# One negation of the row maxima per attention tile step instead of two

## The chip, the cores and the metric

The kernel runs on one core of a Trainium2 chip. The metric is the time of one execution on the device, in microseconds (us). Engines are named as in the profile: PE is TensorE (PEld its weight loads), DVE is VectorE, ACT is ScalarE, POOL is GpSimd, SP issues the DMAs.

## The reference

The input is 8 x 1024 tokens of 512 channels. It is normalized, goes through windowed attention of 16 heads and through a mixture of 32 experts, and both results are added to it. Only the attention is touched:

```python
xn = _layernorm(x, axis=-1)
q = (xn @ Wq.T + bq).reshape(b, H, s, D)      # k and v likewise; H = 16, D = 32, s = 1024
mask = (j >= i - W_SIZE) & (j < i + W_SIZE)   # W_SIZE = 128
scores = jnp.where(mask, qk, 0.0) * scale
probs = jax.nn.softmax(scores, axis=-1)
out = jnp.einsum('bhij,bhjd->bhid', probs, v)
```

A score outside of the window is zero, not minus infinity, so it still has a weight, exp(-maximum). The softmax needs the maximum of each row of scores, negated and scaled, as the bias of the exponential.

## The kernel before

All engines run long streams of instructions, written out in order by hand, one function per engine (`tensor`, `scalar`, `vector`, `gpsimd`, `sync`). Semaphores order them between engines; nothing is scheduled otherwise.

**Attention** (from some 50 to 1700 us) runs over NQ = 32 blocks q of 256 tokens, which are four heads' worth of rows (QH = 4), and within a block over NT = 8 tile steps T; s = 8q + T counts 256 of them. A tile step handles 128 rows of queries for each of the four heads against a window of three tiles of keys (128x384), two at T = 0 and 7 (128x256). `step(s)` of each engine makes what belongs to s + 1 up to the exponentials, and what comes after them for s:

- PE: `scores(s+1, 0)` and `(s+1, 1)` (L481), then up to two projections of the next block's q, k or v (L400, L397; at T = 0 to 3 two, at 5 and 6 one, at 4 and 7 none; at T = 7 x is transposed instead, L383), then `turn_probs(s, 0)`, the transposes of four heads' probabilities (L495), which wait for the fourth exponential of s; then `scores(s+1, 2)` and `(s+1, 3)`, `turn_probs(s, 1)`, `weigh(s-1)` (L514), small work (`misc`) and `turn_probs(s, 2)`. A score product waits for the mask of the score two before it, since there are two banks.
- DVE: `mask_scores` (L995) multiplies the scores of a head with the mask, writes `prob` and the row maximum. `negate(s, pair)` (L1007) makes `neg_max` = -scale x `row_max` for two of the four heads. Between the two masks of pair 0 and those of pair 1 stand `far_weigh` (L972 to L981, at T = 1 and 5), `take_x` (L865, T = 7), `choose` (T = 2), `negate(s+1, 0)`, `take_proj` (L880, L876) and small work (the expert slots at T = 4, L917 to L940). Behind pair 1's masks stand `negate(s+1, 1)`, parts of the next normalization (L842) and `take_turn` (L1017), the copy of the transposes 1.
- ACT: `take_x` (L655), `take_proj` (L670), `take_turn(s, 0)` (L710), then `exps(s+1, 0)` and `exps(s+1, 1)` (L720): each waits for its pair's negation and takes two exponentials, each of a whole row of scores with its sum. Behind pair 1 comes `e_out` (L723), then `copy_att` (L700), `take_turn(s, 2)`.
- POOL: `copy_q` (L1269) spreads the next block's queries, four copies of 2 us per block; also `add_res` (L1220), `fill_slots` (L1228), `norm_rows` (L1248) and `late_add` (L1277).

**The experts** follow, from about 1700 us to the end.

Of the kernel before, what the change touches and what calls it, by code (L numbers as in the profile page):

```python
# [6 lines left out]
ALU = mybir.AluOpType  # L7
ACT = mybir.ActivationFunctionType
# [37 lines left out]
def build(nc, x, Wq, bq, Wk, bk, Wv, bv, w_router, w_gate, w_up, w_down, out):  # L46
# [11 lines left out]
    QH = 4  # L58
# [6 lines left out]
    NS = NQ * NT  # L65
# [8 lines left out]
    SCALE = float(D) ** -0.5  # L74
# [14 lines left out]
    def window(T):  # L89
        first = max(T - 1, 0)  # L90
        return first, min(T + 2, NT) - first
# [4 lines left out]
    def chunk_of(q, T, n):  # L96
        if q + 1 < NQ and CHUNKS[T][n]:
            what, f = CHUNKS[T][n]
            return what, q + 1, f
        return None  # L100
# [22 lines left out]
    for s in range(NS):  # L123
        q, T = divmod(s, NT)
# [28 lines left out]
    with ExitStack() as ctx:  # L153
        tallies = []

        def sem(name, events, by=1, parts=1):
            tallies.append(Tally(ctx.enter_context(nc.semaphore(name)), events, by, parts))
            return tallies[-1]
# [21 lines left out]
        def sb1(name, shape, dt=F32):  # L180
            return sb(name, shape, dt, c1)
# [15 lines left out]
        row_max = sb1("row_max", [P, 2, NT, QH])  # L197
# [31 lines left out]
        neg_max = sb1("neg_max", [P, 2, NT, QH])  # L229
        e_out = sb1("e_out", [P, 2, NT, QH])  # L230
# [33 lines left out]
        per_s = [(s,) for s in range(NS)]  # L264
# [46 lines left out]

        scored = sem("scored", per_sg)
        masked = sem("masked", per_sg)
        negated = sem("negated", [(s, pair) for s in range(NS) for pair in range(2)])
        exped = sem("exped", per_sg)
        out_exped = sem("out_exped", per_s)
        turned = sem("turned", [(j,) for j in turn_order])
# [324 lines left out]
        def scalar(e):  # L642
# [5 lines left out]
            def take_x(tt):  # L648
                j = tt % TPQ
                bank = proj_place["x", tt] % 2  # L650
                e.wait_ge(*x_turned.at(tt))
                if tt >= TPQ and j == 0:
                    e.wait_ge(*projected.at(("v", tt // TPQ - 1, TPQ - 1)))
                    e.wait_ge(*misc_made.at(("products", tt // TPQ - 1)))
                e.activation(xt[:, 0, :, j * P:(j + 1) * P], p_proj[:, bank, :].rearrange("p (k t) -> p k t", k=KT),  # L655
                             ACT.Copy).then_inc(*x_hi.one(tt))

            def take_proj(job):
                what, q, f = job
                if what == "v":  # L660
                    return
                which = "qk".index(what)
                half = f // 2
                e.wait_ge(*projected.at(job))
                if f % 2 == 0:
                    if what == "k":
                        e.wait_ge(*q_in[half].at(q))
                    elif q:
                        e.wait_ge(*k_in[(q - 1) % 2][half].at(q - 1))
                e.activation(stage[:, 0, f, :], p_proj[:, proj_place[job] % 2, 0:QT], ACT.Identity,  # L670
                             bias=bias[:, which, f:f + 1]).then_inc(*proj_hi.one(job))

            def choose(q):
                e.wait_ge(*route.at("ntop", q))
                if q:
                    e.wait_ge(*route.at("gate", q - 1))
                for t in range(TPQ):
                    a = e.activation(expl[:, t], logit[:, t, :], ACT.Exp, bias=ntop[:, t:t + 1],
                                     accum_out=expsum[:, t:t + 1])
                a.then_inc(*route_exp.one(q))  # L680
# [28 lines left out]
                    e.wait_ge(*weighed.at(turn_order[n - PR][0]))  # L709
                e.activation(probT[:, n % PR, :], p_turn[:, n % 2, :], ACT.Copy).then_inc(*copied_act.one((s, jj)))  # L710

            def exps(s, pair):
                if s >= NS:
                    return
                q, T = divmod(s, NT)
                w = window(T)[1] * P
                e.wait_ge(*negated.at(s, pair))
                for g in (2 * pair, 2 * pair + 1):
                    row = prob[:, (s * QH + g) % SR, 0:w]
                    e.activation(row, row, ACT.Exp, bias=neg_max[:, q % 2, T, g:g + 1], scale=SCALE,  # L720
                                 accum_out=row_sum[:, q % 2, T, g:g + 1]).then_inc(*exped.one(s, g))
                if pair == 1:
                    e.activation(e_out[:, q % 2, T, :], neg_max[:, q % 2, T, :],  # L723
                                 ACT.Exp).then_inc(*out_exped.one(s))

            def step(s):
                q, T = divmod(s, NT)
                turns = T == NT - 1 and q + 2 < NQ
                if turns:
                    take_x((q + 2) * TPQ)  # L730
                if T == 2 and q + 1 < NQ:
                    choose(q + 1)
                if chunk_of(q, T, 0):
                    take_proj(chunk_of(q, T, 0))
                take_misc(misc_of(s, 0))
                if turns:
                    take_x((q + 2) * TPQ + 1)
                if chunk_of(q, T, 1):
                    take_proj(chunk_of(q, T, 1))
                take_turn(s, 0)  # L740
                exps(s + 1, 0)
                exps(s + 1, 1)
                copy_att(misc_of(s, 1))
                take_turn(s, 2)
                take_misc(misc_of(s, 1))
# [39 lines left out]
            for tt in range(TPQ, 2 * TPQ):  # L785
                take_x(tt)
            choose(0)
            exps(0, 0)
            exps(0, 1)
            for s in range(NS):  # L790
                step(s)
            for t in phase_end:
# [22 lines left out]
        def vector(e):  # L815
# [138 lines left out]
            def take_misc(job):  # L954
                if job is None:
                    return
                if job[0] in ("route", "place", "sums", "finish"):
                    {"route": take_route, "place": take_place, "sums": take_sums,
                     "finish": take_finish}[job[0]](*job[1:])
# [23 lines left out]
            def mask_scores(s, g):  # L983
                if s >= NS:
                    return
                q, T = divmod(s, NT)
                n = s * QH + g
                w = window(T)[1] * TT
                m_lo = 0 if T else TT
                e.wait_ge(*scored.at(s, g))  # L990
                if s >= 2 and g == 0:
                    e.wait_ge(*turned.at((s - 2, window((s - 2) % NT)[1] - 1)))
                if g == 0 and T == 0 and q >= 2:
                    e.wait_ge(*normed.at(q - 2, 1))
                e.tensor_tensor_reduce(  # L995
                    prob[:, n % SR, 0:CH * w].rearrange("p (t c) -> p c t", c=CH),
                    p_score[:, n % 2, 0:CH * w].rearrange("p (c t) -> p c t", c=CH),
                    mask[:, :, m_lo:m_lo + w], 1.0, 0.0, ALU.mult, ALU.max,
                    row_max[:, q % 2, T, g:g + 1]).then_inc(*masked.one(s, g))

            def negate(s, pair):
                if s >= NS:
                    return
                q, T = divmod(s, NT)
                two = slice(2 * pair, 2 * pair + 2)
                e.wait_ge(*masked.at(s, 2 * pair + 1))
                e.tensor_scalar(neg_max[:, q % 2, T, two], row_max[:, q % 2, T, two], -SCALE, None,  # L1007
                                ALU.mult).then_inc(*negated.one(s, pair))

            def take_turn(s):  # L1010
                if (s, 1) not in turn_place:
# [7 lines left out]
            def step(s):  # L1019
                q, T = divmod(s, NT)  # L1020
                turns = T == NT - 1 and q + 2 < NQ
                mask_scores(s + 1, 0)
                mask_scores(s + 1, 1)
                if T == 1 and 0 < q <= NQ:
                    far_weigh(q - 1, 1)
                if T == 5 and q < NQ:
                    far_weigh(q, 0)
                if turns:
                    take_x((q + 2) * TPQ)
                if T == 2 and q + 1 < NQ:  # L1030
                    choose(q + 1)
                negate(s + 1, 0)
                if chunk_of(q, T, 0):
                    take_proj(chunk_of(q, T, 0))
                take_misc(misc_of(s, 0))
                mask_scores(s + 1, 2)
                mask_scores(s + 1, 3)
                if turns:
                    take_x((q + 2) * TPQ + 1)
                if chunk_of(q, T, 1):  # L1040
                    take_proj(chunk_of(q, T, 1))
                negate(s + 1, 1)
                norms(q, T)
                take_turn(s)
                take_misc(misc_of(s, 1))
# [76 lines left out]
            choose(0)  # L1122
            take_place(0)
            e.wait_ge(*table_clear.at(0))
            for pair in range(2):
                mask_scores(0, 2 * pair)
                mask_scores(0, 2 * pair + 1)
                negate(0, pair)
            for s in range(NS - 1):
                step(s)  # L1130
                if s == NS - 3:
# [451 lines left out]
```

## Time and profile before

| | us |
|---|---|
| median of 3 runs (2491.46 to 2506.52) | 2500.03 |
| the profiled execution | 2495.89 |
| its span, from first to last instruction | 2494.0 |
| PE busy | 2307.0 (93%) |
| DVE busy | 1896.7 (76%) |
| ACT busy | 1427.1 (57%) |
| POOL busy | 1152.1 (46%) |
| L720 ACT exponentials, 1024 | 593.3 |
| mean granted TensorE clock | 0.986 |

A busy share is a mean over attention and experts, which have different limits. The span is what the rows' clock runs over; the execution's own time is 1.9 us longer.

### The profile page before, as it was taken

The page shows a single profiled execution, that of the slowest core. Times are in us where ns is not written, and L with a number is a line of the kernel's source. Part 1 is how long each engine was busy: PE and PEld are TensorE (multiplying, and loading weights), DVE is VectorE, ACT ScalarE, POOL GpSimd, SP SyncE. Part 2 cuts the span into 40 slices and gives each one's busy share as a digit, 9 for nine tenths or more (in the row PEclk, how much of TensorE's full clock was granted, in tenths as well). Part 3 has the DMA queues.
Part 4 walks back from the last instruction along what each step waited for, and adds up shares of the span by engine and source line. Part 5 has one row for each costly group of instructions (what it writes and reads, how often), then busy time and mean ns, then how long its engine had stood idle before and what let it go on. Part 6 is the DMA issues. An engine that isn't in the chain of part 4 may idle for free.

```text
span 2494.0 us, 54705 instructions
## 1 busy us (share of the span) xinstructions
PE 2307.0 (93%) x19764; PEld 2010.7 (81%) x19764; DVE 1896.7 (76%) x5079; ACT 1427.1 (57%) x3790; POOL 1152.1 (46%) x1309
## 2 busy tenths in 40 slices
PE   5999999999999989998999998987999999999998
PEld 4887778877878778877787877876889889898897
DVE  5899988998898988989888899885555555545553
ACT  2666666666666666666666666674344444444442
POOL 3233432444333343344334335225766666666663
PEclk9999999999999999999999999998999999999999
DMA  6444754665565565466446557455656556566561
GB/s 176 110 114 118 195 136 103 158 176 127 124 183 117 128 194 123 110 158 182 119 122 184 116 132 208 95 141 200 214 193 208 189 194 218 179 205 204 184 212 54
DMA packets 359117, 393.02 MB, mean 158 GB/s; under 512 B 170686, under 2 KB 236350, under 8 KB 356800
## 3 DMA queue, kind: packets, MB, share of 16 engines
q1 hardware_dynamic: 336832, 339.30, 49.4%
q0 software_dynamic: 22016, 50.24, 6.1%
q8 instruction: 157, 2.57, 0.4%
q14 instruction: 112, 0.92, 0.1%
HBM read 196.50 MB, written 105.01 MB: 121 GB/s over the span
## 4 chain that ended last, share of the span: by engine, by line
PE 59%; DVE 25%; issue 5%; DMA 3%; SPq 3%; ACT 2%; POOL 2%; DVEq 0%; POOLq 0%; ACTq 0%
DVE prob L995 13%; PE p_proj L400 11%; PE p_score L579 9%; PE p_turn L579 9%; PE p_proj L599 7%; PE p_turn L495 6%; PE p_att L599 3%; PE p_score L481 3%; DVE neg_max L1007 3%; PE p_proj L397 3%; PE p_att L514 3%; PE p_misc L436 2%; SPq L1393 2%; DVE den L975 2%; PE p_misc L558 2%
## 5 line engine op out<-in xcount | busy, mean ns | idle before, releaser
L720 ACT ACTIVATE prob<-prob,neg_max 128x384 f32<-128x384 f32 (+1 forms) x1024 | 593.3, 582 | 242.4 <-DVE neg_max L1007 237.9
L995 DVE CUSTOM_DVE_ANT_0 prob<-p_score,mask 128x384 f32<-128x384 f32 x768 | 575.1, 823 | 91.6 <-PE p_score L481 91.2
L495 PE MATMUL p_turn<-ident,prob 128*128 128x128 f32 x2816 | 438.0, 278 | 63.3 <-ACT prob L720 62.9
L495 PEld LDWEIGHTS p_turn<-ident,prob 128*128 128x128 f32 x2816 | 331.7, 142 | 108.1 <-ACT prob L720 75.9
L400 PE MATMUL p_proj<-xt,wt 128*128 128x256 f32 x3072 | 389.8, 282 | 6.5 <-DVE wt L858 1.9
L400 PEld LDWEIGHTS p_proj<-xt,wt 128*128 128x128 f32 x3072 | 380.4, 190 | 14.7 <-DVE xt L865 10.1
L481 PE MATMUL p_score<-ks,qn 96*128 96x384 f32 (+1 forms) x1024 | 326.5, 384 | 62.2 <-DVE row_max L995 44.3
L1248 POOL TENSOR_TENSOR ao<-far_e,rden 128x128 f32<-128x128 f32 x256 | 94.3, 400 | 584.6 <-DVE far_e L952 584.6
L710 ACT ACTIVATE probT<-p_turn 128x512 f32<-128x512 f32 x448 | 261.9, 585 | 107.2 <-PE p_turn L495 106.0
L579 PE MATMUL p_score<-xe,wsplit 128*128 128x320 f32 x1536 | 254.4, 315 | 3.9 <-DVE hid L1075 2.7
L481 PEld LDWEIGHTS p_score<-ks,qn 96*128 96x128 f32 x1024 | 164.6, 192 | 109.1 <-DVE row_max L995 85.7
L1269 POOL CAST qn<-q_land 96x1024 fp32r<-96x1024 f32 x128 | 251.7, 1988 | 0.0
L755 ACT ACTIVATE wsplit<-wraw 128x2048 fp32r<-128x2048 f32 x96 | 180.0, 1908 | 119.0 <-PE p_att L599 118.4
L579 PE MATMUL p_turn<-xe,wsplit 128*128 128x320 f32 x1536 | 246.9, 310 | 0.0
L579 PEld LDWEIGHTS p_score<-xe,wsplit 128*128 128x128 f32 x1536 | 232.7, 191 | 8.7 <-DVE hid L1075 3.0
L579 PEld LDWEIGHTS p_turn<-xe,wsplit 128*128 128x128 f32 x1536 | 231.4, 188 | 0.0
L1319 POOL TENSOR_TENSOR wsplit<-wraw,wsplit 128x2048 fp32r<-128x2048 f32 x32 | 156.7, 4896 | 131.3 <-ACT wsplit L755 131.3
L773 ACT ACTIVATE hparts<-hid 128x320 fp32r<-128x320 f32 x128 | 60.4, 472 | 269.4 <-DVE hid L1075 269.4
L514 PE MATMUL p_att<-probT,vn 128*32 128x128 f32 x5632 | 208.8, 279 | 0.0
L1059 DVE TENSOR_TENSOR wsplit<-wraw,wsplit 128x2048 fp32r<-128x2048 f32 x64 | 147.4, 2303 | 77.9 <-ACT wsplit L755 77.9
L720 ACT ACTIVATION_READ_ACCUMULATOR prob<-prob,neg_max 128x1 f32 x1024 | 193.2, 189 | 0.0
L397 PE MATMUL p_proj<-wt,xt 128*128 128x512 f32 x768 | 189.6, 395 | 3.2 <-DVE wt L858 3.2
(135 smaller groups left out, 3905.6 us busy)
## 6 DMA issues: line engine op xcount, KB each, us to landing
q_land<-stage SPq DMA_DIRECT2D x512, 64.0 KB, 2.0
ks<-stage SPq DMA_DIRECT2D x512, 64.0 KB, 2.1
wraw<-in_L_ffn_w_gate SPq DMA_DIRECT2D x32, 1024.0 KB, 5.7
wraw<-in_L_ffn_w_up SPq DMA_DIRECT2D x32, 1024.0 KB, 6.6
wraw<-in_L_ffn_w_down SPq DMA_DIRECT2D x32, 1024.0 KB, 5.2
res<-in_L_attn_x SPq DMA_DIRECT2D x64, 256.0 KB, 4.6
sum_rows<-res SPq DMA_DIRECT2D x64, 256.0 KB, 2.6
xn_rows<-xn SPq DMA_DIRECT2D x64, 256.0 KB, 2.9
```

The costliest lines, as they stand in the source:

```text
L397: m = e.matmul(p_proj[:, r, :], xt[:, a, k, f * P:(f + 1) * P], wt[:, 2, b, k, :], start=i == 0, stop=i == len(terms) - 1)
L400: m = e.matmul(p_proj[:, r, 0:QT], wt[:, which, a, k, f * P:(f + 1) * P], xt[:, b, k, :], start=i == 0, stop=i == len(terms) - 1)
L481: e.matmul(p_score[:, n % 2, 0:nj * P], qn[:, row + T * TT:row + (T + 1) * TT, :].rearrange("p t c -> p (t c)"), ks[q % 2][:, :, row + fir ...
L495: m = e.transpose(p_turn[:, n % 2, g * P:(g + 1) * P], prob[:, (s * QH + g) % SR, jj * P:(jj + 1) * P], ident[:])
L514: m = e.matmul(p_att[g * D:(g + 1) * D, (T % 4) * P:(T % 4 + 1) * P], vn[:, q % 2, first + jj, g * D:(g + 1) * D], probT[:, turn_place[s, ...
L579: m = e.matmul(bank[:, r, 0:CAP], wsplit[:, i % RS, a, k, f * P:(f + 1) * P], xe[:, e_ % 2, b, k, :], start=j == 0, stop=j == len(terms) - 1)
L599: m = e.matmul(ybank[n % 3][0:w, :], hparts[:, a, f, r * P:r * P + w], wsplit[:, i % RS, b, f, :], start=j == 0, stop=j == len(terms) - 1)
L710: e.activation(probT[:, n % PR, :], p_turn[:, n % 2, :], ACT.Copy).then_inc(*copied_act.one((s, jj)))
L720: e.activation(row, row, ACT.Exp, bias=neg_max[:, q % 2, T, g:g + 1], scale=SCALE, accum_out=row_sum[:, q % 2, T, g:g + 1]).then_inc(*expe ...
L755: e.activation(wsplit[:, i % RS, 0], wraw[:, i % RW], ACT.Copy).then_inc(*w_hi.one(i))
L995: e.tensor_tensor_reduce(prob[:, n % SR, 0:CH * w].rearrange("p (t c) -> p c t", c=CH), p_score[:, n % 2, 0:CH * w].rearrange("p (c t) -> ...
L1269: e.tensor_copy(dst[:, :, j * w:(j + 1) * w, :], src[:, :, j * w:(j + 1) * w, :]).then_inc(*q_spread.one(q, j))
```

## The change

`negate` runs once per tile step, behind the fourth mask, and makes all four columns of `neg_max`. `exps` waits once and takes four exponentials in a row. The order of everything else on each engine stays. The semaphore `negated` counts steps instead of pairs.

```diff
-        negated = sem("negated", [(s, pair) for s in range(NS) for pair in range(2)])
+        negated = sem("negated", per_s)
...
-            def exps(s, pair):
+            def exps(s):
...
-                e.wait_ge(*negated.at(s, pair))
-                for g in (2 * pair, 2 * pair + 1):
+                e.wait_ge(*negated.at(s))
+                for g in range(QH):
                     row = prob[:, (s * QH + g) % SR, 0:w]
                     e.activation(row, row, ACT.Exp, bias=neg_max[:, q % 2, T, g:g + 1], scale=SCALE,
                                  accum_out=row_sum[:, q % 2, T, g:g + 1]).then_inc(*exped.one(s, g))
-                if pair == 1:
-                    e.activation(e_out[:, q % 2, T, :], neg_max[:, q % 2, T, :],
-                                 ACT.Exp).then_inc(*out_exped.one(s))
+                e.activation(e_out[:, q % 2, T, :], neg_max[:, q % 2, T, :],
+                             ACT.Exp).then_inc(*out_exped.one(s))
...
-                exps(s + 1, 0)
-                exps(s + 1, 1)
+                exps(s + 1)
...
-            def negate(s, pair):
+            def negate(s):
...
-                two = slice(2 * pair, 2 * pair + 2)
-                e.wait_ge(*masked.at(s, 2 * pair + 1))
-                e.tensor_scalar(neg_max[:, q % 2, T, two], row_max[:, q % 2, T, two], -SCALE, None,
-                                ALU.mult).then_inc(*negated.one(s, pair))
+                e.wait_ge(*masked.at(s, QH - 1))
+                e.tensor_scalar(neg_max[:, q % 2, T, :], row_max[:, q % 2, T, :], -SCALE, None,
+                                ALU.mult).then_inc(*negated.one(s))
...
-                negate(s + 1, 0)
                 if chunk_of(q, T, 0):
                     take_proj(chunk_of(q, T, 0))
...
-                negate(s + 1, 1)
+                negate(s + 1)
```

The first step, ahead of the loop, is changed in the same way.

## Rows read from the trace of the kernel before

**Rows 1.** Busy time and count of each engine, from 100 to 1500 us.

```profile
100.00:1500.00 1400.00, 1292.67 (x12806) 1112.25 (x12806) 1255.12 (x3853) 921.05 (x2822) 541.55 (x811) 0.99 0.56 141
```

**Rows 2.** Waits, 100 to 1500 us: total us, times, longest.

```profile
PE p_turn L495 <- ACT prob L720: 50.7, 51, 1.4
```

**Rows 3.** Timeline, T=7 into T=0: start, us, instruction, [idle before <- releaser].

```profile
825.47 5.85 POOL L1269 CAST qn<-q_land 96x1024 fp32r<-96x1024 f32 x3
...
827.53 1.90 DVE L1007 TENSOR_SCALAR neg_max<-row_max 128x2 f32<-128x2 f32 x1
...
829.47 0.51 ACT L720 ACTIVATE prob<-prob,neg_max 128x256 f32<-128x256 f32 x1 [1.61 <-DVE neg_max L1007]
...
829.97 0.49 ACT L720 ACTIVATE prob<-prob,neg_max 128x256 f32<-128x256 f32 x1
...
830.61 0.66 PE L495 MATMUL p_turn<-ident,prob 128*128 128x128 f32 x4 [1.19 <-ACT prob L720]
...
831.65 0.69 DVE L865 TENSOR_TENSOR xt<-p_proj,xt 128x512 fp32r<-128x512 f32 x1 [0.67 <-ACT xt L655]
...
832.26 0.16 DVE L1007 TENSOR_SCALAR neg_max<-row_max 128x2 f32<-128x2 f32 x1
832.32 0.59 DVE L995 CUSTOM_DVE_ANT_1 prob<-p_score,mask 128x256 f32<-128x256 f32 x1
...
833.96 3.10 PE L400 MATMUL p_proj<-xt,wt 128*128 128x256 f32 x24
...
834.52 0.50 ACT L720 ACTIVATE prob<-prob,neg_max 128x256 f32<-128x256 f32 x1
...
837.81 0.60 PE L495 MATMUL p_turn<-ident,prob 128*128 128x128 f32 x4
```

**Rows 4.** Timeline of the same block, around T=4.

```profile
858.80 0.81 DVE L995 CUSTOM_DVE_ANT_0 prob<-p_score,mask 128x384 f32<-128x384 f32 x1 [1.14 <-PE p_score L481]
...
860.74 0.61 ACT L720 ACTIVATE prob<-prob,neg_max 128x384 f32<-128x384 f32 x1 [0.25 <-DVE neg_max L1007]
...
862.10 0.65 PE L495 MATMUL p_turn<-ident,prob 128*128 128x128 f32 x4 [0.85 <-ACT prob L720]
...
862.33 0.81 DVE L995 CUSTOM_DVE_ANT_0 prob<-p_score,mask 128x384 f32<-128x384 f32 x1
...
863.26 0.17 DVE L917 TENSOR_TENSOR seen<-seen,onehot 128x32 bf16<-128x32 bf16 x1
...
864.30 0.79 DVE L995 CUSTOM_DVE_ANT_0 prob<-p_score,mask 128x384 f32<-128x384 f32 x1
...
866.24 2.96 PE L397 MATMUL p_proj<-wt,xt 128*128 128x512 f32 x12
```

**Rows 5.** Timeline of the same block, T=5 and T=6.

```profile
865.17 1.03 POOL L1228 DMA_INDIRECT slot_table<-id_gate,slot_of  x1 [2.66 <-DVE id_gate L940]
...
868.73 1.98 POOL L1269 CAST qn<-q_land 96x1024 fp32r<-96x1024 f32 x1
...
868.96 1.80 DVE L975 TENSOR_TENSOR den<-n_out,e_out 128x16 f32<-128x16 f32 x1
...
870.79 0.17 DVE L978 TENSOR_TENSOR den<-den,row_sum 128x16 f32<-128x16 f32 x1
...
872.65 0.39 PE L481 MATMUL p_score<-ks,qn 96*128 96x256 f32 x1 [0.41 <-DVE row_max L995]
...
873.32 0.39 PE L481 MATMUL p_score<-ks,qn 96*128 96x256 f32 x1 [0.28 <-DVE row_max L995]
...
874.12 0.61 ACT L720 ACTIVATE prob<-prob,neg_max 128x384 f32<-128x384 f32 x1
...
876.35 0.60 PE L495 MATMUL p_turn<-ident,prob 128*128 128x128 f32 x4
```

**Rows 6.** Waits in the last block, 1655 to 1693 us.

```profile
PE p_turn L495 <- ACT prob L720: 4.9, 5, 2.0
```

**Rows 7.** Negations as a group, 100 to 1500 us: busy, mean ns, idle before.

```profile
L1007 DVE TENSOR_SCALAR neg_max<-row_max 128x2 f32<-128x2 f32 x435 | 148.6, 342 | 7.4
```

More of the change, by code:

```diff
@@ L787, in scalar @@
             choose(0)
-            exps(0, 0)
-            exps(0, 1)
+            exps(0)
             for s in range(NS):
@@ L1124, in vector @@
             e.wait_ge(*table_clear.at(0))
[L1125 to L1128, printed above, removed]
+            for g in range(QH):
+                mask_scores(0, g)
+            negate(0)
             for s in range(NS - 1):
```

## The prediction

> **What bounds the kernel now.** I read the profile from the whole to the one place. By the stages, between 100 and 1500 us TensorE is busy 1293 of 1400 us and VectorE 1255 [rows 1]: no spare engine to speak of, and neither is the bound everywhere. The stretch from 50 to 1692 us is attention, 32 blocks of 8 tile steps; most blocks take 50.7 us, every fourth some 54 us. The waits say where ScalarE comes in: TensorE's transposes of the probabilities wait for its exponentials, 50.7 us in 51 times [rows 2]. The timeline of an ordinary block (829 to 880 us) then shows that those 51 sit in two places. I call a tile step by its T, 0 to 7; its scores are masked, negated and exponentiated while the program is in step T-1, its transposes come in step T.
>
> At T=7, negation 1 is issued at 827.53, while GpSimd copies qn (three copies from 825.47), and is not through before 829.4; the last two exponentials follow at 829.47 and 829.97, TensorE has idled 1.19 us and starts the transposes at 830.61 [rows 3]. At T=4 TensorE idles 0.85 us, until 862.10 [rows 4]. 28 waits of 0.85 us make 24; the other 23, in 27 blocks, have 27 us, 1.17 each. In the other six steps the last exponential is done well ahead: at T=6, a tight one, it ends at 874.73 and the transposes start at 876.35 [rows 5]. That is 1.6 us to spare; the roomiest, T=0, ends at 835.02 and starts at 837.81, 2.8 to spare [rows 3], and the other four lie between.
>
> From T=7's transposes the path goes on through ScalarE's split of x and VectorE's half of it (it waits 0.67 us for ScalarE), then the mask at 832.32, and TensorE's projections at 833.96, which run with no idle to speak of until T=4 [rows 3, 4].
>
> **What the change does, and its price.** Removed: one of two VectorE negations in each of 256 steps. Added: the first two exponentials of a step now wait for the fourth mask. One negation reads four columns instead of two. The trace has none of that width; its two-column form takes 0.16 us and an operation on 16 columns 0.17 [rows 3, 5]; four columns lie between, and I take no difference.
>
> *ScalarE.* Today the first pair runs ahead of negation 1, the second right behind it. After: all four behind it. The last exponential ends later by one pair: at T=4 by two of 128x384, 0.61 each, 1.21 us; at T=7 by two of 128x256, 0.50 each, 1.00 [rows 3, 4]. Queued behind them on ScalarE are the exponential of the far score, the copy of the previous step's third transposes, and, behind T=7, both copies of x, all later by as much.
>
> *T=0 to 3, 5, 6.* The 1.2 us fit in the 1.6 to 2.8 us that TensorE arrives later [rows 5]. Cost nothing; with that cover gone each would cost up to 1.2 us per block. Beside them stands ScalarE's first half of a projection, which VectorE needs; at T=1 it comes behind four exponentials and a copy of attention and has least to spare. I cost it at nothing too, and a tenth or two per block lies inside A's range below.
>
> *T=4.* The transposes move from 862.10 to 863.3. The scores behind them are ready some 0.9 us later (the transposes, partly overlapped, and 0.4 for a score product [rows 5]), so the third mask of T=5 can start at about 864.2; it starts at 864.30 now [rows 4]. So VectorE loses nothing. TensorE has no more wait of 0.21 us inside the step, so it leaves for the next projection 1.0 us late, 867.2 for 866.24. But in T=6's scores it waits 0.41 and 0.28 us for the masks [rows 5]; 0.3 us are left at most. VectorE does not see these either: between them stands its wait of 1.8 us at 868.96 for GpSimd's copy of qn, begun at 868.73 [rows 5]. I cost T=4 at nothing; if neither wait took it, it would be 1.0 us in each block.
>
> *T=7.* Here nothing hides it. +1.00 us.
>
> *VectorE's gain.* A removed negation gives 0.06 us where VectorE goes on at once (832.26 to 832.32), about 0.15 where it also waited for the maximum (862.33 + 0.81 = 863.14, the end of the mask, to 863.26, and masks in a row start a little ahead of each other's end) [rows 3, 4]. Most steps don't keep it: at T=4 VectorE then waits 1.14 us for scores [rows 4]. Two places do. At T=5 everything behind the negation comes 0.15 earlier: the slots, GpSimd's two scatters from 865.17, its copies, and with them the end of the negation at T=7 [rows 4, 5]. And at T=0 the mask follows the split of x directly, 0.07. Neither is below nothing; 0 and 0.17 are the ends.
>
> The Trainium skill bears on the long negation. The page "SBUF — State Buffer", section "Who interferes with whom", has the shared port pair of VectorE and GpSimd as a lock: who starts first holds it for the whole instruction. The 1.90 us at 827.53 and the 1.80 at 868.96, both ending with a copy, agree.
>
> *Sum per ordinary block:* 1.00 - 0.15 - 0.07 = +0.78 us. 23 of some 27 blocks in the stretch end with TensorE waiting for these exponentials; over 31 block boundaries that is 26. 26 x 0.78 = 20.3. The five other boundaries (long blocks, where TensorE waits for keys) only get VectorE's 0.15: -0.8.
>
> *The last block* has no projections to fill TensorE; there it waits for exponentials 5 times in 38 us [rows 6]. Each pays 1.0 to 1.2 us, less where VectorE's queue catches up: 5 x 1.2 = 6 at most, 1 at least; I take 4.5. The expert stage, from about 1700 us on, has none of these instructions and only starts later.
>
> Total 20.3 - 0.8 + 4.5 = +24 us. The profiled execution took 2495.9 us (span 2494.0), so 2519.9 of its kind; it is 4.1 us below the median of the runs shown, 2500.0, against which I forecast **2524 us**. Half a per cent, 12.5 us, is about what a measurement can tell here from no change.
>
> **Rivals.**
>
> *A. Forecast: T=7's second pair is on the path.* 55%. Its own range is 2512 to 2540.
>
> *B. No measurable change.* The price at T=7 is eaten: VectorE's gains carry everywhere (0.15 in each of 256 steps would be 38 us), or the boundary's delay is made up by a wait that I don't see between T=0 and T=4. For it: VectorE is 90% busy [rows 1]. Against: TensorE shows no wait there that a later start would shorten, but for some 0.2 us for the far part. With a third of VectorE's gain, 13 us, carried beyond mine: 2511. With 0.4 us more made up per boundary, 10 us: 2514. Together 2501. 18%.
>
> *C. Faster: the negation at T=7 slips in ahead of the copy.* The first of the three copies ends near 827.4 (5.85 / 3 = 1.95 after 825.47), the negation is issued at 827.53 [rows 3], so it misses by 0.1 us. Were it issued ahead of that second copy it would take 0.2, the four exponentials would start at 827.7 and end at 829.7 instead of 830.47: 0.8 us earlier than now, all of it in TensorE's 1.19 us of idle. 26 x (0.8 + 0.07) = 23 us less: 2477. It decides at 0.1 us. Against it: by my sum the copies move 0.15 the other way, and the fourth mask waits for TensorE's projection, 0.1 later after T=4. The skill's "SBUF — State Buffer", same section, says that issue order decides who blocks; by that rule this is what a shift of 0.1 us would do. 8%.
>
> *D. T=4 counts too.* Neither of the two waits takes the 1.0 us: 31 x 1.0 more, 2555; with the 0.3 us left over per block, 2533. It decides where TensorE is over 1.7 us late, past the end of VectorE's wait. 14%.
>
> *E. The waits on GpSimd are what the removed negations mostly cost.* Negations take 148.6 us in 435 [rows 7]; at 0.16 each they'd be 70, so 79 us are waits, and some 47 of these (1.74 in each of 27 blocks) belong to the negation at T=7, which stays. Up to 32 could go, but the long blocks where they lie end on late keys. All of it gained would be 2492. 5%.
>
> **How the numbers follow.** Faster by over 0.5%: C and half of E, 0.10. Same: B and the rest of E, 0.20. Slower: A and D, 0.70 with the roundings. The range for 8 in 10 takes A, B and the lower case of D: 2499 to 2548; C, D's full price and E's lie outside it.
>
> **What would show it.** After: ScalarE runs four exponentials in a row behind every negation; TensorE's wait at T=7 grows from 1.19 to about 2.0 us, at T=4 from 0.85 to about 2.05, and the waits for masks at T=5 disappear; the negation at T=7 still takes about 1.8 us; ordinary blocks take 51.5 us instead of 50.7; no wait for exponentials at T=0 to 3, 5, 6. I am wrong if the negation at T=7 is short (C), if blocks lengthen by 1.8 us (D), or if TensorE's wait at T=7 doesn't grow (B).

## The result and the profile after

| | before | after |
|---|---|---|
| median, us | 2497.71 (2491.46 to 2506.52, 4 runs) | 2540.41 (2536.02 to 2544.16, 4 runs) |
| ratio to before | | 1.0153 (95%: 1.0104 to 1.0203) |
| profiled span, us | 2494.0 | 2541.4 |
| DVE busy, us | 1896.7 | 1835.4 |
| TensorE waits for exponentials, 100 to 1500 us | 50.7 us, 51 times | 101.9 us, 53 times |
| mean granted clock | 0.986 | 0.958 |
| an ordinary block, us | 50.7 | 51.3, 52.0 or 54.1 |

The change makes the kernel slower by 1.5%, 38 us by the ratio and 43 us by the medians; the forecast was +24 and a range up to 2548. A block's length here and below is the time from its first mask to that of the next; ordinary are the blocks 2, 3, 6, 7 and so on to 27. The "long" blocks are every fourth one, 0, 4, 8 and so on.

The busy time of the engines from 100 to 1500 us, as in [rows 1]; behind the five engines stands the granted clock:

```profile
100.00:1500.00 1400.00, 1281.38 (x12452) 1117.22 (x12450) 1167.88 (x3526) 881.58 (x2748) 526.84 (x783) 0.95 0.54 137
```

The waits of the same stretch, as in [rows 2]:

```profile
PE p_turn L495 <- ACT prob L720: 101.9, 53, 2.6
```

And the negations, as in [rows 7]:

```profile
L1003 DVE TENSOR_SCALAR neg_max<-row_max 128x4 f32<-128x4 f32 x211 | 77.3, 366 | 3.1
```

VectorE does less (3526 instructions), and the number of waits for exponentials stays while their length doubles. The clock fell from 0.99 to 0.95. The mean of a negation is still 366 ns, so the one that stays has the waits.

The timeline of the ordinary block that ends at 847 us, T=7 into T=0, answers to [rows 3]:

```profile
842.54 5.83 POOL L1263 CAST qn<-q_land 96x1024 fp32r<-96x1024 f32 x3
...
844.61 1.91 DVE L1003 TENSOR_SCALAR neg_max<-row_max 128x4 f32<-128x4 f32 x1
...
846.55 0.51 ACT L720 ACTIVATE prob<-prob,neg_max 128x256 f32<-128x256 f32 x1 [2.60 <-DVE neg_max L1003]
...
848.04 0.49 ACT L720 ACTIVATE prob<-prob,neg_max 128x256 f32<-128x256 f32 x1
...
848.68 0.66 PE L495 MATMUL p_turn<-ident,prob 128*128 128x128 f32 x4 [2.18 <-ACT prob L720]
...
849.72 0.69 DVE L862 TENSOR_TENSOR xt<-p_proj,xt 128x512 fp32r<-128x512 f32 x1 [1.67 <-ACT xt L655]
...
850.33 0.59 DVE L992 CUSTOM_DVE_ANT_1 prob<-p_score,mask 128x256 f32<-128x256 f32 x1
...
851.83 0.16 DVE L1003 TENSOR_SCALAR neg_max<-row_max 128x4 f32<-128x4 f32 x1
...
852.59 3.14 PE L400 MATMUL p_proj<-xt,wt 128*128 128x256 f32 x24
```

One copy of GpSimd after another from 842.54; the negation issued into the second of them takes 1.91 us, as before; now four exponentials follow it, TensorE idles 2.18 us in place of 1.19, and VectorE waits 1.67 us in place of 0.67 for ScalarE's half of x. ScalarE takes up that half without an idle moment behind its exponentials, so the delay reaches VectorE through ScalarE's own queue, and TensorE's wait stands beside it: in the blocks where TensorE idles only some 1.5 us here, VectorE still waits 1.67. The third mask of T=0 follows the split of x directly: 0.61 us behind 849.72.

The same block around T=4, answering to [rows 4, 5]:

```profile
827.36 0.61 ACT L720 ACTIVATE prob<-prob,neg_max 128x384 f32<-128x384 f32 x1 [1.45 <-DVE neg_max L1003]
...
829.17 0.60 ACT L720 ACTIVATE prob<-prob,neg_max 128x384 f32<-128x384 f32 x1
...
829.63 0.16 DVE L914 TENSOR_TENSOR seen<-seen,onehot 128x32 bf16<-128x32 bf16 x1
...
829.92 0.66 PE L495 MATMUL p_turn<-ident,prob 128*128 128x128 f32 x4 [2.04 <-ACT prob L720]
...
830.78 0.82 DVE L992 CUSTOM_DVE_ANT_0 prob<-p_score,mask 128x384 f32<-128x384 f32 x1
...
833.51 2.96 PE L397 MATMUL p_proj<-wt,xt 128*128 128x512 f32 x12
...
835.53 1.66 DVE L972 TENSOR_TENSOR den<-n_out,e_out 128x16 f32<-128x16 f32 x1
...
839.27 0.80 PE L481 MATMUL p_score<-ks,qn 96*128 96x256 f32 x2
```

TensorE idles 2.04 us where it idled 0.85. The third mask of T=5 starts 0.86 us behind the transposes and TensorE leaves for the projection 3.59 us behind them; before it was 4.14, and the listed waits for masks in between are gone. VectorE's operation at 835.53 waits for GpSimd as before. At 839.27 the score products no longer wait 0.41 and 0.28 us.

What no row of before had is the clock. Three stretches of the same execution at T=7 and T=0 (behind the engines stand the clock, the share of DMA and GB/s): the idle one, the one behind it, the next:

```profile
846.50:848.60 2.10, 0.00 (x0) 0.00 (x0) 1.55 (x6) 2.05 (x9) 1.87 (x1) 1.00 0.66 144
849.50:853.00 3.50, 3.50 (x34) 2.71 (x33) 3.28 (x9) 2.13 (x7) 0.00 (x0) 0.51 0.43 65
853.00:856.00 3.00, 3.00 (x27) 3.00 (x27) 1.53 (x5) 1.67 (x8) 0.00 (x0) 1.00 0.00 0
```

and at T=4 and T=5 of another block, where the transposes start at 619.82 behind 2.05 us of idle:

```profile
618.00:620.50 2.50, 0.68 (x6) 0.69 (x7) 2.39 (x15) 2.34 (x8) 1.03 (x1) 1.00 0.43 96
620.50:628.00 7.50, 7.50 (x47) 6.05 (x47) 5.37 (x17) 4.16 (x12) 5.23 (x4) 0.54 0.57 178
628.00:631.00 3.00, 3.00 (x33) 2.48 (x35) 1.62 (x5) 0.60 (x1) 0.00 (x0) 1.00 0.95 208
```

The granted clock falls to 0.5 of full speed, 1.2 GHz of 2.4, about a microsecond behind each of these idle stretches, and comes back after some 3.4 or 6.8 us of work. I call such a stretch at the lower level a spell. Between 100 and 1500 us there are 28 with 137 us in all, 16 short and 12 long; before there were 5 with 21 us. 13 of the short ones stand behind a wait of about 2.17 us at T=7, and 11 of the long ones behind a wait of 2.03 to 2.57 us at T=4. An ordinary block takes 51.3 us without a spell (6 of 14), 52.0 with the short one at T=7 (3) and 54.1 with that one and a long one at T=4 (5), 52.5 in the mean. The Trainium skill, page "TensorE: Matmul & The Clock Gate", section "Part 1: The HAM clock gate", has two levels, set by how busy TensorE has been recently. The trace agrees: its granted clock is 0.5 or 1.0, and the lower level follows idle stretches.

### The profile page after: what moved, and what is told of

It reads as the page before. It is cut to its first block, busy times and chain, and to the rows that moved or that the text cites. A ratio compares the mean times of both kernels' runs of the same rounds, so it can differ in the third digit from the quotient of the medians.

```text
span 2541.4 us, 54449 instructions
## 1 busy us (share of the span) xinstructions
PE 2341.0 (92%) x19764; PEld 2056.2 (81%) x19764; DVE 1835.4 (72%) x4823; ACT 1408.0 (55%) x3790; POOL 1159.0 (46%) x1309
## 3 DMA queue, kind: packets, MB, share of 16 engines
q8 instruction: 157, 2.57, 0.4%
## 4 chain that ended last, share of the span: by engine, by line
PE 66%; DVE 18%; ACT 7%; issue 4%; SPq 3%; DMA 2%; POOL 1%; DVEq 0%; POOLq 0%; ACTq 0%
PE p_proj L400 10%; DVE prob L992 9%; PE p_turn L579 8%; PE p_score L579 8%; PE p_turn L495 8%; PE p_proj L599 7%; PE p_proj L397 6%; ACT prob L720 6%; PE p_score L481 4%; PE p_att L514 4%; PE p_att L599 3%; DVE neg_max L1003 3%; SPq L1387 2%; PE p_misc L436 2%; PE p_misc L558 2%
## 5 line engine op out<-in xcount | busy, mean ns | idle before, releaser
L495 PE MATMUL p_turn<-ident,prob 128*128 128x128 f32 x2816 | 455.4, 286 | 128.9 <-ACT prob L720 128.8
L495 PEld LDWEIGHTS p_turn<-ident,prob 128*128 128x128 f32 x2816 | 342.1, 146 | 177.0 <-ACT prob L720 142.9
L481 PE MATMUL p_score<-ks,qn 96*128 96x384 f32 (+1 forms) x1024 | 318.7, 388 | 12.7 <-DVE row_max L992 7.3
L514 PE MATMUL p_att<-probT,vn 128*32 128x128 f32 x5632 | 227.8, 297 | 0.0
L397 PE MATMUL p_proj<-wt,xt 128*128 128x512 f32 x768 | 206.1, 421 | 3.1 <-DVE wt L855 3.1
L514 PEld LDWEIGHTS p_att<-probT,vn 128*32 128x32 f32 x5632 | 151.2, 117 | 49.5 <-issue 47.5
```

The costliest lines, as they stand in the source:

```text
L397: m = e.matmul(p_proj[:, r, :], xt[:, a, k, f * P:(f + 1) * P], wt[:, 2, b, k, :], start=i == 0, stop=i == len(terms) - 1)
L481: e.matmul(p_score[:, n % 2, 0:nj * P], qn[:, row + T * TT:row + (T + 1) * TT, :].rearrange("p t c -> p (t c)"), ks[q % 2][:, :, row + fir ...
L495: m = e.transpose(p_turn[:, n % 2, g * P:(g + 1) * P], prob[:, (s * QH + g) % SR, jj * P:(jj + 1) * P], ident[:])
L514: m = e.matmul(p_att[g * D:(g + 1) * D, (T % 4) * P:(T % 4 + 1) * P], vn[:, q % 2, first + jj, g * D:(g + 1) * D], probT[:, turn_place[s, ...
```

## The experiments

**Two alone: lateness, and the removed negation.** The first run keeps both negations and makes all exponentials late; the second has one negation and keeps the first pair early, with a bias of zero.

```diff
-                e.wait_ge(*negated.at(s, pair))
+                e.wait_ge(*negated.at(s, 1))
```

> Both negations stay where they are before the change; only the two first exponentials of a step also wait for the second negation. Theory (the lateness of the exponentials is the whole price, the removed negation a small gain of some 0.22 us per block): 5 to 10 us slower than the change itself, so 47 to 52 us over the kernel before, with TensorE's waits at T=4 and T=7 of about 2 us and its granted clock down to 0.95 in attention. Rival (the four-column negation, or its place, costs): close to the kernel before, within 15 us.

Measured: 1.0246 (1.0229 to 1.0263), some 61 us slower; the clock in attention 0.95, TensorE's waits 98.4 us in 54. Lateness alone costs more than the whole change, by 23 us (16 by the medians) where I expected 5 to 10: the gain that it lacks is larger than I had it, as the next run shows. That run leaves out the subtraction of the maximum for two heads of four.

```diff
+    SPLIT = ()
...
-                e.wait_ge(*negated.at(s, pair))
+                e.wait_ge(*(negated.at(s, 1) if pair else masked.at(s, 1)))
...
-                    e.activation(row, row, ACT.Exp, bias=neg_max[:, q % 2, T, g:g + 1], scale=SCALE,
+                    e.activation(row, row, ACT.Exp, bias=neg_max[:, q % 2, T, g:g + 1] if pair else 0.0, scale=SCALE,
...
-                two = slice(2 * pair, 2 * pair + 2)
+                if s >= NS or (not pair and T not in SPLIT):
+                    return
+                two = slice(2 * pair, 2 * pair + 2) if T in SPLIT else slice(0, QH)
```

> One negation for four heads as in the change, but the first two exponentials of a step start as early as before, behind the second mask, with a bias of zero in place of the negated maximum (so for heads 0 and 1 the maximum is not subtracted). Theory: the gain of the removed negation alone, 5 to 10 us faster than the kernel before, clock as before (0.99 in attention). Rival (VectorE bounds attention): 0.15 us in each of 256 steps, 38 us faster.

Measured: 0.9917 (0.9891 to 0.9943), some 21 us faster where I had 5 to 10. The two runs together, +61 and -21, make 40, about the 38 to 43 of the change. Its waits:

```profile
PE p_turn L497 <- ACT prob L722: 50.8, 51, 1.5
```

They are those of before, so the gain comes from elsewhere. Ordinary blocks take 50.3 us, 0.4 less, and no more; but every fourth block takes 52.4 (mean of 7) in place of 53.7 and the one behind it 50.2 in place of 51.6. 14 blocks of those at 1.35 us are 19 us of the 29 by which the 31 blocks are shorter in this execution. Rival E, which I had at 5%, is this part: the waits of removed negations on GpSimd in and behind the long blocks. In the kernel before, the first negations of a step take 23 us beyond 0.16 each in these two kinds of block, nearly all of it in some that begin while a GpSimd instruction runs, and nothing beyond it in the ordinary ones. The second negations, which stay, then wait 9 us longer there than before, so 14 us of waits are gone; where the rest of the 19 comes from is not shown.

**One place at a time.** The change at all steps but T=4, then at all but T=7, written as an edit of the kernel before.

```diff
+    SPLIT = (4,)                  # (7,) in the second
...
-                for g in (2 * pair, 2 * pair + 1):
+                for g in (2 * pair, 2 * pair + 1) if T in SPLIT else range(QH):
...
-                two = slice(2 * pair, 2 * pair + 2)
+                if s >= NS or (not pair and T not in SPLIT):
+                    return
+                two = slice(2 * pair, 2 * pair + 2) if T in SPLIT else slice(0, QH)
```

> The change at every step but T=4, which keeps its two negations and pairs. Theory (TensorE's idle time at T=4, now 2 us, is what the clock falls after, 6.8 us at the lower level in 14 of 31 blocks): these spells go, and with them some 20 us of the 43, leaving about 20 to 25 over the kernel before. Rival (the clock falls for another reason, or T=4 is hidden in full): no different from the change, 40 us over.

> The change at every step but T=7, which keeps its two negations and pairs. Theory: the 1.0 us on the path at T=7 and the spells of 3.4 us behind it go, 26 x 0.78 = 20 us and some 10 to 15 of clock; what is left is T=4's spells and the last block: 5 to 20 us over the kernel before. Rival (T=7's delay is made up by later waits): 35 to 43 over.

Measured: 1.0043 (1.0026 to 1.0060) with T=4 in pairs, 1.0029 (1.0009 to 1.0048) with T=7 in pairs. The same stretch, first T=4 in pairs:

```profile
100.00:1500.00 1400.00, 1289.84 (x12687) 1113.56 (x12686) 1202.29 (x3628) 896.49 (x2797) 532.18 (x801) 0.98 0.55 139
```

then T=7:

```profile
100.00:1500.00 1400.00, 1305.63 (x12747) 1135.10 (x12747) 1182.98 (x3648) 900.50 (x2813) 539.31 (x808) 0.96 0.55 140
```

Each gives back 1.1 to 1.2%, about 30 us by the ratios. With T=4 in pairs ordinary blocks take 51.3 to 52.1 us, one of them 53.0, and none 54; 51.3 is also what a block without a spell takes in the change. So at full clock T=4 costs nothing, as forecast. Its idle time costs 2.1 us where a long spell falls behind it: 54.1 us for the 52.0 of a block that has the spell at T=7 alone. With T=7 in pairs a block without a spell takes 50.3 us (there are two), so T=7's late exponentials cost 1.0 us, as forecast; with a short spell at T=4 it takes 50.8 to 51.0, with a long one 52.4.

For T=4 in pairs I had expected 20 to 25 us over before; it was 11 (13 by the medians). Of the 25 us by which its blocks are shorter than the change's, 10.5 lie in the ordinary ones and 14 in the long ones and those behind them; what changed in these beside the spells is not shown. With T=7 in pairs it was 7, within my 5 to 20.

**Both places in pairs.**

```diff
+    SPLIT = (4, 7)
```

> The change at every step but T=4 and T=7, which keep two negations and pairs. Theory (the lateness costs only where TensorE has no slack): as fast as the run with one negation and early exponentials, ordinary blocks of 50.3 us and 15 to 25 us less than the kernel before, clock 0.98 to 0.99 in attention. Rival (prices at T=4 and T=7 don't add up, a third place costs): within 5 us of the kernel before, or slower.

Measured: 0.9896 (0.9876 to 0.9915), 26 us faster, ordinary blocks of 50.3 us. That is as fast as with early exponentials at every step, so nowhere else does the lateness cost. The two places together give back 2.6%, near the sum of 1.1 and 1.2.

**The clock by itself.** The change, with products that nobody reads in TensorE's two waits.

```diff
+                if T == 4 and q + 1 < NQ:
+                    r = proj_bank(("v", q + 1, 0))
+                    for _ in range(14):
+                        e.matmul(p_proj[:, r, 0:QT], wt[:, 0, 0, 0, 0:P], wt[:, 1, 0, 0, 0:QT], start=True, stop=True)
+                if T == 7 and q + 2 < NQ:
+                    for _ in range(14):
+                        e.matmul(p_att[:, 3 * P:4 * P], wt[:, 0, 0, 0, 0:P], wt[:, 1, 0, 0, 0:P], start=True,
+                                 stop=True, skip_group_check=True)
                 turn_probs(s, 0)
```

> The change, and on TensorE 14 products that nobody reads ahead of the first transposes at T=4 and at T=7 (1.5 to 1.8 us of work in waits of about 2 us). Theory (half of the loss is the clock that falls after these two idle stretches): no spells at the lower clock, granted clock 0.99 in attention, every ordinary block 51.3 us and 15 to 25 us faster than the change, so about 20 over the kernel before. Rival (the clock falls for another reason, the waits cost by themselves): as the change or slower, clock 0.95.

Measured: 1.0051 (1.0032 to 1.0071), with more work than the change and 29 us (of the medians) faster than it, where I had 15 to 25:

```profile
100.00:1500.00 1400.00, 1350.66 (x13499) 1186.94 (x13498) 1215.65 (x3618) 899.43 (x2807) 537.68 (x804) 1.00 0.55 140
```

Ordinary blocks take 51.4 us (mean of 14) and the clock is 1.00. Two thirds of the slowdown, 1.0 of 1.5%, is the clock, and it goes when TensorE is kept busy; what is left, the late exponentials less the gains, is 0.5%. VectorE's wait at T=7 stays although TensorE has work there, which again puts the delay on ScalarE's queue:

```profile
412.87 1.76 PE L542 MATMUL p_att<-wt 128*128 128x128 f32 x14
...
416.31 0.69 DVE L875 TENSOR_TENSOR xt<-p_proj,xt 128x512 fp32r<-128x512 f32 x1 [1.64 <-ACT xt L665]
```

**GpSimd's copy and the negation at T=7.** Rival C said that the negation misses being short by 0.1 us. Here the third copy of qn in a block waits for it; in the kernel before, in the change, with T=4 in pairs, and with T=4 and T=7 in pairs.

```diff
                     e.wait_ge(*scored.at((q - 1) * NT + 2 * j + 1, QH - 1))
+                if q and j == 2:
+                    e.wait_ge(*negated.at((q - 1) * NT + NT - 1, 1))
                 w = 2 * TT
```

> The kernel before with nothing but the wait on GpSimd: its third copy of qn in a block comes behind the second negation of T=7. Theory: the negation at T=7 takes 0.2 us and TensorE's wait there goes, 0.7 to 1.2 us per block, 20 to 35 us less than the kernel before; the first negation of T=0, which the change takes away, now meets a copy and gives some of it back. Rival (nothing of the gain is the wait's own, it needs the single negations): within 10 us of before.

> The change as it is, with GpSimd's third copy of qn waiting for the negation of T=7. Theory: the four exponentials at T=7 end 0.8 us ahead of where the second pair ends before the change, TensorE's wait there is under 0.5 us, the spells behind it are gone and only T=4's stay: 0 to 15 us less than the kernel before. Rival: as the change, 35 to 45 over.

> One negation at every step but T=4, with the wait on GpSimd. Theory (with the negation at T=7 short, four exponentials behind it just about fit): TensorE waits 0.2 to 0.6 us at T=7, no spells at the lower clock; ordinary blocks of 48.8 to 49.5 us, 35 to 55 us less than before, up to 15 slower than the run that also splits T=7. Rival (T=7 must stay in pairs): 20 us or more slower than that run.

> T=4 and T=7 in pairs as in the run with both split, and GpSimd's third copy of qn in a block waits for the negation of T=7. Theory (the negation at T=7 is short once it comes ahead of that copy, and TensorE's wait at T=7 hangs on it): negations at T=7 of 0.2 us, no wait for exponentials at T=7, another 0.8 to 1.2 us less per block, 40 to 60 us less than the kernel before. Rival (the copy only moves its wait to the next negation or past the next block's scores): within 10 us of the run without this wait.

| | ratio to before | 95% | median us | ordinary block |
|---|---|---|---|---|
| before, with the wait | 0.9928 | 0.9902 to 0.9953 | 2477.6 | 50.1 |
| the change, with it | 1.0020 | 1.0005 to 1.0035 | 2502.6 | 50.9 (median; 49.6 to 52.4) |
| T=4 in pairs, with it | 0.9847 | 0.9821 to 0.9872 | 2458.0 | 49.6 |
| T=4 and 7 in pairs, with it | 0.9729 | 0.9707 to 0.9750 | 2430.3 | 48.6 |

The kernel before with the wait, its timeline at T=7 and T=0:

```profile
405.02 0.17 DVE L1007 TENSOR_SCALAR neg_max<-row_max 128x2 f32<-128x2 f32 x1
...
405.32 3.97 POOL L1271 CAST qn<-q_land 96x1024 fp32r<-96x1024 f32 x2 [0.35 <-DVE neg_max L1007]
...
408.03 1.29 DVE L1007 TENSOR_SCALAR neg_max<-row_max 128x2 f32<-128x2 f32 x1
```

The negation at T=7 takes 0.17 us, the copies start behind it, and VectorE no longer waits for ScalarE's half of x; then the first negation of T=0, at 408.03, meets them and takes 1.29. T=4 and T=7 in pairs:

```profile
399.28 0.17 DVE L1009 TENSOR_SCALAR neg_max<-row_max 128x2 f32<-128x2 f32 x1
...
399.50 0.50 ACT L722 ACTIVATE prob<-prob,neg_max 128x256 f32<-128x256 f32 x1
399.59 4.00 POOL L1273 CAST qn<-q_land 96x1024 fp32r<-96x1024 f32 x2 [0.35 <-DVE neg_max L1009]
...
400.00 0.50 ACT L722 ACTIVATE prob<-prob,neg_max 128x256 f32<-128x256 f32 x1
...
403.78 0.16 DVE L1009 TENSOR_SCALAR neg_max<-row_max 128x4 f32<-128x4 f32 x1
```

There is no first negation at T=0 to meet the copies, and the one at 403.78 comes behind them. The last exponential of T=7 ends well ahead of TensorE, and the waits for exponentials are down to 31.7 us in 33. So the single negation is worth 1.5 us per ordinary block once the copy is out of the way, and 0.4 before. The best run gains 67 us where I had expected 40 to 60, the kernel before with the wait 18 by the ratio and 21 by the medians, at the lower end of my 20 to 35. The change with the wait on GpSimd stayed above before, where I had expected 0 to 15 us less: 26 spells with 113 us remain, 23 of them at T=4. There a block takes 49.6 us without a spell, 50.9 with a short one and 52.4 with a long one. With T=4 alone in pairs I had expected up to 15 us over the best run; it is 28, 1.0 us per block. TensorE waits only 0.44 us at T=7 there, as expected, but VectorE waits 0.96 us for ScalarE's half of x behind the four exponentials, and in the best run it does not:

```profile
405.10 0.69 DVE L867 TENSOR_TENSOR xt<-p_proj,xt 128x512 fp32r<-128x512 f32 x1 [0.96 <-ACT xt L657]
```

**The last block in pairs**, added to that fastest kernel:

```diff
+    def paired(s):
+        return s % NT in SPLIT or s >= NS - NT
```

> As the run with T=4 and T=7 in pairs and the wait on GpSimd, and the eight steps of the last block in pairs too, where TensorE has no projections to fill the wait. Theory: 3 to 8 us less than that run, 2422 to 2428 us. Rival (the last block hides it behind the first weights and tokens of the experts): no difference.

Measured: 0.9740 (0.9717 to 0.9762), 2432.9 us against 2430.3: no difference that the runs can tell, and not my 3 to 8 us less. Why the last block costs nothing is not shown. The fastest kernel is the one with T=4 and T=7 in pairs and the wait on GpSimd, 2.7% faster than before.

## Why the prediction was right, and where it was not

- **Slower, by the second pair at T=7.** The size was right, the path was not. TensorE's wait there was to grow from 1.19 to about 2.0 us and grew to 2.18 in the block shown (some 1.5 where the block before had a spell at T=4); T=7 in pairs gives back 1.0 us per block without a spell. But the prediction lets the path go on "From T=7's transposes" on TensorE. It runs from the exponentials through ScalarE's own queue to the split of x: VectorE's wait for it grows from 0.67 to 1.67 us, stays at 1.64 with the filler and at 0.96 where TensorE waits only 0.44. Both paths are 1.00 us later, so the sum did not suffer; the forecast for T=4 alone in pairs with the wait on GpSimd did.
- **T=4 costs nothing.** Right as a sum of durations, wrong as a cost. The wait of 2.05 us was forecast (2.04 measured), as was what would take it up: the waits for masks at 839.27. What I did not ask is what TensorE does in 2 us of idle: its clock falls. The waits that I named as cover hid the late start and not the slower products behind it; the long spell there adds 2.1 us to a block. The step that failed is "I cost T=4 at nothing", and with it the sum, which has no term for the clock; a short spell behind T=7 adds 0.7 us (52.0 for 51.3). With the filler the change costs +0.5%, without +1.5%.
- **VectorE's gain of 0.22 us per block.** Mis-sized, twice. In ordinary blocks it is about 0.4 (50.3 us for 50.7 with the negation alone removed). Counted from the third mask of T=4, the last exponential of T=7 ends at 22.37 us before and at 22.06 with the negation alone removed, 0.31 for my 0.15; in the change it ends at 23.10. An ordinary block without a spell is 0.6 us longer than before, for my +0.78. And in the long blocks and those behind them I gave the gain 0.15 or nothing, where the removed negations gave 1.35.
- **The last block.** 4.5 us forecast. With the filler the stretch from its first mask to the end is 842.2 us for 839.2, so 3.0; but this stretch is 839.0 and 841.5 in the two kernels with T=4 and T=7 in pairs, which are alike in it, so 3.0 is hardly clear of its spread. Putting the block in pairs gave nothing measurable.
- **The sum.** +24 against +43 by the medians. With the filler it is +13: my sum was 11 too high there, mostly by the long blocks, and about 29 short for the clock. Two misses of opposite sign made it look nearer than it was. That 2540 lies inside the range is in part luck: it is just past rival A's own 2512 to 2540, and the range reached 2548 for the lower case of D, a lateness of 0.3 us per block at T=4 that did not come.
- **Rival B** fell. **D** came true in the wrong way: ordinary blocks are 1.7 us longer in the mean, close to its sign of 1.8, yet by the clock and not by lateness. **C**'s mechanism is real, as the last runs show, but the change doesn't set it off: the negation is issued into the second copy as before. **E** is real in the long blocks.

## What to carry to other kernels

An instruction merged with its neighbour saves its own time and makes the first of its consumers wait for the last of its inputs; price that at each step by the slack of whoever waits there, on every engine that stands behind it in a queue, and merge only where there is some: here at six steps of eight, which turns +1.5% into -1.0%. A wait that grows on TensorE must be priced twice, once for what is late and once for the clock behind it, even where the lateness is hidden. And look which long instruction the surviving one lands in: moving GpSimd's copy behind the negation gave another 1.7%.

## What the runs showed of the hardware

- TensorE's granted clock went to its lower level, 1.2 GHz, behind idle stretches of about 2 us in a stream that is otherwise 92% busy, but not behind each. In the change each of the 13 waits of about 2.17 us at T=7 has a short spell behind it and none of those of some 1.5 us has; of the 26 waits of 2.03 to 2.57 us at T=4, 13 have one. With T=4 in pairs, 8 of the 14 waits at T=7 in ordinary blocks, all of 2.1 us or more, have none. What decides between them is not shown. Waits of 0.85 to 1.2 us before the change left 5 spells in the same time. Products that nobody reads, 1.8 us of them at T=7 and 1.9 us at T=4, brought the 28 spells down to 3.
- A negation of four columns takes 0.15 to 0.17 us where nothing holds it, as one of two columns does.
- A small VectorE instruction issued 0.1 us into a GpSimd copy of 2 us waits for its end: 1.9 us for 0.17. With the order turned around it takes 0.17 us and the copy starts 0.3 us after the negation started.
